# Load-paced weight folds with wide query folds, and a latent attention layer scaled behind its values

**Trace summary.** The page is one execution under the profiler, slowest core; times in us unless marked ns, Lnnn a source line. Parts: engine busy times, 40 slices in busy tenths (PEclk is TensorE's granted clock), DMA queues, the critical chain, the costliest instruction groups (busy, mean ns, idle before and its releaser), DMA issues.

```text
span 172.8 us, 3168 instructions; the slowest of 8 cores (170.0 to 172.8 us)
## 1 busy us (share of the span) xinstructions
PE 160.3 (93%) x1268; PEld 128.1 (74%) x1268; DVE 86.6 (50%) x237; ACT 58.2 (34%) x132; POOL 17.0 (10%) x45
## 2 busy tenths in 40 slices
PE   7899999899999999999697999898999997999983
PEld 5576888799999999887365679896576865466681
DVE  0799900351443235952899615724646650913651
ACT  2135233311011127243788732412054022052220
POOL 1283001500000000010000003003000202000010
PEclk9999999958999999999999999999999999999999
DMA  5899999999999998175000000000000000000000
GB/s 61 248 287 315 336 339 353 333 342 358 308 338 326 270 372 290 40 224 207 2 4 0 2 0 4 0 0 0 4 0 4 0 0 0 4 0 0 4 0 30
DMA packets 6813, 23.35 MB, mean 135 GB/s; under 512 B 1016, under 2 KB 2768, under 8 KB 6032
## 3 DMA queue, kind: packets, MB, share of 16 engines
q1 hardware_dynamic: 6800, 23.16, 41.8%
HBM read 23.03 MB, written 0.13 MB: 134 GB/s over the span
## 4 chain that ended last, share of the span: by engine, by line
PE 78%; DVE 8%; ACT 4%; DMA 3%; issue 3%; POOL 2%; SPq 1%; DVEq 0%; ACTq 0%; POOLq 0%
PE PS L1125 14%; PE PS L1138 6%; PE PS L1387 6%; PE PS L1065 6%; PE PS L1057 3%; PE PS L1285 3%; DMA less<-in_rope 3%; PE PS L1358 3%; PE PS L1013 2%; PE PS L1219 2%; PE PS L1235 2%; PE PS L1208 2%; PE PS L1186 2%; PE PS L1403 2%; PE PS L1412 2%
## 5 line engine op out<-in xcount | busy, mean ns | idle before, releaser
L1125 PEld LDWEIGHTS PS<-XT,WE 128*128 128x128 f32 x200 | 25.8, 209 | 0.3
L1125 PE MATMUL PS<-XT,WE 128*128 128x128 f32 x200 | 26.1, 293 | 0.0
L1065 PE MATMUL PS<-ones 128*128 128x128 f32 x130 | 22.6, 312 | 1.1 <-DVE absum L668 1.1
L1065 PEld LDWEIGHTS PS<-ones 128*128 128x128 f32 x130 | 19.2, 216 | 4.7 <-issue 3.5
L421 ACT ACTIVATE WE<-PS 128x512 f32<-128x512 f32 (+4 forms) x22 | 9.8, 449 | 25.6 <-PE PS L1369 11.2
L355 POOL TENSOR_TENSOR RS<-MV,eps 128x1 f32<-128x1 f32 x8 | 1.8, 228 | 127.7 <-DVE MV L634 127.7
L790 DVE TENSOR_REDUCE arena<-PS 128x4 f32<-128x1024 f32 x8 | 9.2, 1217 | 7.1 <-PE PS L1358 7.1
L752 DVE SCALAR_TENSOR_TENSOR gated<-early,PS 128x512 f32<-128x512 f32 (+2 forms) x7 | 4.4, 631 | 15.7 <-ACT early L487 11.8
L1138 PE MATMUL PS<-WE,early 128*128 128x256 f32 x50 | 12.0, 383 | 0.0
L487 ACT ACTIVATE early<-PS 128x512 f32<-128x512 f32 (+2 forms) x7 | 3.9, 553 | 21.7 <-PE PS L1125 21.7
L1387 PE MATMUL PS<-WE,arena 32*128 32x128 f32 x128 | 10.9, 296 | 0.0
(11 more groups left out here) (220 smaller groups left out, 254.7 us busy)
## 6 DMA issues: line engine op xcount, KB each, us to landing
WE<-in_experts SPq DMA_DIRECT2D x5, 1536.0 KB, 29.1
arena<-in_out SPq DMA_DIRECT2D x4, 640.0 KB, 20.6
arena<-in_mix SPq DMA_DIRECT2D x4, 576.0 KB, 10.1
arena<-in_wq SPq DMA_DIRECT2D x4, 512.0 KB, 13.1
arena<-in_w SPq DMA_DIRECT2D x1, 1408.0 KB, 26.7
WE<-in_experts SPq DMA_DIRECT2D x1, 1152.0 KB, 16.6
WE<-in_experts SPq DMA_DIRECT2D x1, 768.0 KB, 29.7
arena<-in_w3T SPq DMA_DIRECT2D x1, 640.0 KB, 28.4
```

Of the source, the lines that this page charges most:

```text
L1065: mm(PS[:, bank, 0:P], ones[:, :], ones[:, :], start=True, stop=True)
L1125: last = mm(PS[:, bank, f * P:(f + 1) * P], w[:, c, f * P:(f + 1) * P], XT[:, c, :], start=c == 0, stop=c == 1)
```

**Timings so far.**

| what | value |
|---|---|
| time, median of 3 runs | 174.84 us |
| profiled execution, its own time | 174.9 us |
| profiled execution, span of the slowest core (core 1) | 172.8 us |
| spans of the eight cores | 170.0 to 172.8 us |
| TensorE matmul busy | 160.3 us (93%) |
| VectorE, ScalarE busy | 86.6, 58.2 us |
| mean granted clock of core 1 | 0.980 |
| bytes moved by DMA | 23.35 MB |

**Task.**

```python
# reference(), layers 0 and 1 (layers 2 and 3 follow in the same manner)
x = x + tanh(g_xattn[0]) * L0_xattn(ctx_512, layernorm(x), Wq, Wk, gamma)   # a graph from ctx
x = x + tanh(g_ffn[0])   * L0_ffn(layernorm(x), ...)      # 16 experts, top 6, and a shared one
x = x + tanh(g_xattn[1]) * L1_xattn(layernorm(x), ctx_512, ...)
x = x + tanh(g_ffn[1])   * L1_ffn(layernorm(x), w1, w2, w3)   # weights quantised to -1, 0, 1

# L0_xattn: sim = Q K^T summed over heads; keep the 76 largest of each row, sigmoid, symmetrise
A = sigmoid(sim) * (sim >= 76th largest of the row)
out = (1 - gamma) * h + gamma * (A + A^T) / 2

# L1_xattn: 16 heads over a latent kv of 64 columns
q_hk = (h @ Wq.T).reshape(b, s, 16, 128)
q_big = einsum('bshk,hkq->bshq', q_hk, w_kc_q)            # q: 192
kv = kv_c * cos + rotate_half(kv_c) * sin                 # 64 columns
q_r = einsum('bshq,hqr->bhsr', q_big, W_qr)               # r: 64
k_r = einsum('bld,hdr->bhlr', kv, W_kr)
attn = softmax(einsum('bhsr,bhlr->bhsl', q_r, k_r))
ctx_c = einsum('bhsl,bld->bhsd', attn, kv)
out = einsum('bhsd,hkd->bshk', ctx_c, w_kc_kv).reshape(b, s, 2048) @ Wo.T
```

**Change tried.** The front's loads, folds and drains are put in a new order: query folds are made by rows and transposed, key folds give 128 output rows each, the graph transposes stand ahead of the last query fold. The first ternary weights are loaded ahead of the last two expert groups. In the latent layer the exponents stay unscaled, their sums come from matmuls with ones, and queries are made for one item at a time.

```diff
 # order of the banks (a bank is filled and drained once for each entry)
-    v = [[((6, 0)[n % 2], ("latent", "v", n))] for n in range(ITEMS)]
+    v = [[((6, 1)[n % 2], ("latent", "v", n))] for n in range(ITEMS)]
+    q = [[((6, 5)[n % 2], ("latent", "q", n))] for n in range(ITEMS)]
...
 # SyncE: loads
             sp.dma_start(start[:, :], a["start"]).then_inc(context_loaded, 16)
-            sp.dma_start(X[:, :], a["x"]).then_inc(first_loaded, 16)
-            sp.dma_start(gates[:, :], a["gates"]).then_inc(first_loaded, 16)
-            sp.dma_start(rope, a["rope"]).then_inc(rope_loaded, 16)
-            sp.dma_start(ident[:, :], a["ident"]).then_inc(ident_loaded, 16)
-            sp.dma_start(wkr1, a["wkr1"]).then_inc(keys_loaded, 16)
-            for n in range(4):
-                sp.dma_start(mix1[n], a["mix1"][n]).then_inc(mix_loaded[n], 16)
-                if n:
-                    query_weights(n - 1)
-            query_weights(3)
+            mixing_weights(0)
+            query_weights(0)
+            mixing_weights(1)
+            query_weights(1)
+            sp.dma_start(wkr1, a["wkr1"]).then_inc(keys_loaded, 16)
+            for n in (2, 3):
+                mixing_weights(n)
+                query_weights(n)
...
-            for g in range(NG - 1):
+            for g in range(NG - 2):
                 experts(g)
             wait_filled(sp, "fold", "mixed", 3)
             sp.wait_ge(pool_pads, 2)
             sp.dma_start(w12[:, :, 0:H1], a["w12"]).then_inc(up_loaded, 16)
-            experts(NG - 1)
+            for g in (NG - 2, NG - 1):
+                experts(g)
 # ScalarE: x, ident, gates and rope are loaded by its queue
+            act.dma_start(X[:, :], a["x"]).then_inc(x_loaded, 16)
+            act.dma_start(ident[:, :], a["ident"]).then_inc(ident_loaded, 16)
+            act.dma_start(gates[:, :], a["gates"]).then_inc(gates_loaded, 16)
+            act.dma_start(rope, a["rope"]).then_inc(rope_loaded, 16)
...
 # ScalarE: the abs sums of w12 one expert group earlier; no sums with the exponents
-                if g == NG - 2:
+                if g == NG - 3:
                     act.wait_ge(up_loaded, 16)
                     weight_sum(0, w12[:, 0:2, :])
                     weight_sum(1, w12[:, 2:4, :])
...
                         last = act.activation(PR[:, n, k * S:(k + 1) * S], PS[:, bank, i * S:(i + 1) * S], ACT.Exp,
-                                              bias=NM[:, n, k:k + 1], scale=RS[:, :],
-                                              accum_out=DEN[:, n, k:k + 1])
+                                              bias=NM[:, n, k:k + 1], scale=RS[:, :])
...
 # VectorE: scale(n) goes, the values are scaled as they are drained
-            def scale(n):
-                link(inverse("latent", n))
-                rows = PR[:, n, :].rearrange("p (k s) -> p k s", k=HG)
-                dve.tensor_tensor(rows, rows, DEN[:, n, :].unsqueeze(2).to_broadcast([P, HG, S]), ALU.mult) \
-                    .then_inc(probs_ready, 1)
+            def latent_values_out(n):
+                bank = wait_filled(dve, "latent", "v", n)
+                link(dve.reciprocal(gated[:, 0:2 * P], PS[:, bank, 2 * P:4 * P]))
+                dve.tensor_tensor(OT[:, n % 2, :], PS[:, bank, 0:2 * P], gated[:, 0:2 * P], ALU.mult) \
+                    .then_inc(drained[bank], 1)
...
 # VectorE: in the expert loop; also signs(2) before maxima(0), and fold-out drains 2 and 3
-            thresholds(0, 0, 2)
-            signs(0)
+                if g == NG - 2:
+                    thresholds(0, 0, 2)
+                    signs(0)
...
 # TensorE
             def fold_keys(n):
-                bank = begin("fold", "keys", n)
-                for h in range(4):
-                    rows, at = DC * (h % 2), (h // 2) * S
-                    last = mm(PS[rows:rows + DC, bank, at:at + S], wkr1[rows:rows + DC, 2 * n + h // 2, :], kvT[rows:rows + DC, :],
-                              start=True, stop=True)
-                end(last, "fold", "keys", n)
+                banks = [begin("fold", "keys", 2 * n + r) for r in range(2)]
+                for q in range(2):
+                    for r in range(2):
+                        rows = slice(r * DC, (r + 1) * DC)
+                        last = mm(PS[:, banks[r], q * S:(q + 1) * S], wkr1[rows, 2 * n + q, :], kvT[rows, :],
+                                  start=True, stop=True)
+                        if q == 1:
+                            end(last, "fold", "keys", 2 * n + r)
...
                 for h in range(4):
-                    for c in range(2):
-                        last = mm(PS[:, bank, c * D + h * DC:c * D + (h + 1) * DC],
-                                  wq1[:, 4 * n + h, c * P:(c + 1) * P], CQ[:, 4 * n + h, :], start=True, stop=True)
+                    rows, i = slice(DC * (h % 2), DC * (h % 2 + 1)), h // 2
+                    last = mm(PS[rows, bank, i * D:(i + 1) * D], CQ[:, 4 * n + h, :], wq1[:, 4 * n + h, :],
+                              start=True, stop=True)
                 end(last, "fold", "query", n)
+            def fold_turned(n):
+                wait_drained(pe, "fold", "query", n)
+                bank = begin("fold", "turned", n)
+                for c in range(2):
+                    for i in range(2):
+                        at = (2 * c + i) * P
+                        last = pe.transpose(PS[:, bank, at:at + P], GT[:, i, c * P:(c + 1) * P], ident[:, :])
+                end(last, "fold", "turned", n)
...
+            def half_busy(count, bank):
+                for _ in range(count):
+                    mm(PS[:, bank, 0:P], ones[DC:, :], ones[DC:, :], start=True, stop=True)
...
-            for n in range(4):
-                fold_keys(n)
-            keep_busy(2, 6)
-            fold_mixed(0)
-            for n in range(1, 4):
-                fold_mixed(n)
-                fold_mix(n - 1)
-                keep_busy(2, 6)
-                fold_query(n - 1)
+            # mixed(0), mix(0), kr, query(0), mixed(1), turned(0), mix(1), query(1) come before this,
+            # with one or two keep_busy between them
+            pe.wait_ge(keys_loaded, 16)
+            wait_drained(pe, "kr", 0)
+            fold_keys(0)
+            fold_mixed(2)
+            fold_turned(1)
+            keep_busy(1, 6)
+            fold_mix(2)
+            keep_busy(1, 6)
+            fold_query(2)
+            keep_busy(1, 6)
+            fold_mixed(3)
+            fold_turned(2)
+            keep_busy(1, 6)
             fold_mix(3)
+            fold_keys(1)
             for i in range(2):
                 wait_drained(pe, "sim", i)
             bank = begin("graph", 0)
...
             fold_query(3)
+            keep_busy(3, FREE)
+            fold_turned(3)
+            keep_busy(4, FREE)
             turn("moe")
...
             def latent_turned(n):
                 banks = [begin("latent", f"t{t}", n) for t in range(2)]
-                keep_busy(2, banks[0])
-                pe.wait_ge(probs_ready, n + 1)
+                wait_drained(pe, "latent", "s0", n)
+                wait_drained(pe, "latent", "s1", n)
...
+                for sums in range(2):
+                    for t in range(2):
+                        for e in range(2):
+                            at = n * 512 + e * 2 * P
+                            last = mm(PS[e * DC:(e + 1) * DC, bank, sums * 2 * P:(sums + 1) * 2 * P],
+                                      ones[:, 0:DC] if sums else VV[:, t, :], PT[:, t, at:at + 2 * P],
+                                      start=t == 0, stop=t == 1, skip_group_check=True)
...
             latent_queries(0)
             latent_queries(1)
             latent_scores(0)
+            latent_queries(2)
+            latent_scores(1)
+            latent_queries(3)
             fold_out(0)
-            latent_scores(1)
+            latent_scores(2)
+            latent_turned(0)
             fold_out(1)
-            latent_turned(0)
-            latent_scores(2)
+            latent_scores(3)
+            latent_turned(1)
             fold_out(2)
             latent_values(0)
-            latent_scores(3)
-            latent_turned(1)
-            fold_out(3)
+            latent_turned(2)
             latent_output(0)
             latent_values(1)
-            latent_turned(2)
+            fold_out(3)
             latent_output(1)
             latent_turned(3)
             latent_values(2)
+            latent_output(2)
             latent_values(3)
-            latent_output(2)
             latent_output(3)
```

More of the change, by code:

```diff
@@ L58, in latent_fills @@
     t = [[(4 + x, ("latent", f"t{x}", n)) for x in range(2)] for n in range(ITEMS)]
-    v = [[((6, 0)[n % 2], ("latent", "v", n))] for n in range(ITEMS)]
-    order = s[0] + s[1] + [(6, ("fold", "out", 1))] + t[0] + s[2] + [(7, ("fold", "out", 2))]
-    order += v[0] + s[3] + t[1] + [(7, ("fold", "out", 3))] + v[1] + t[2] + t[3] + v[2] + v[3]
-    return order + [(7, ("latent", "y", 0))]
```

(175 more changed lines are left out.)

25 lines of the change are left out of this document (12 added, 13 removed).

**Predicted.** TensorE was taken to set the end nearly everywhere, with loads capping the front's gain at 8 to 10 us. 174.8 - 8.8 (front and experts) - 1.2 (latent layer) = 164.8 us, range 161.8 to 169.0.

**After the run.** Change in run time: +7.5%.

The changed kernel takes 187.41 us (187.24 to 187.69, four runs) against 174.50 us for the kernel before on the same chip: a ratio of 1.0755, 95% interval 1.069 to 1.082. It is 12.9 us slower where 10 us faster was forecast. In the last two experiments cores 0 to 3 ran longer and at a lower clock in the kernel before as well, so those two times have no interval and what is compared is read on cores 4 to 7.

A forecast was written before the change was run, and what follows sets the result against it.

The forecast's parts named there:

- the front and the expert layer 8.8 us shorter: Front through layer-3 key and value matmuls: earlier start plus fuller clock count 9.4 us, loads cap it, 8.8 taken.
- the latent layer 1.2 us shorter: Latent layer: waits and eight fillers go, matmuls of sums and reciprocals are added; net gain about 1.2 us.
- a reciprocal in each drain adds half a microsecond at the tail: Latent layer, drains of the values: the added reciprocals cost half a microsecond at the tail.
- its rival: Front: load waits lower TensorE's clock from about 8 us, folds take up to twice as long; 176 us, slower 0.04.
- a plain gain of 2.6 us: Latent layer: eight fillers that stood before the transposes, 2.6 us, go.
- The wait for the first exponents and their scale: Latent layer: TensorE's waits of about 2.7 us, mostly for the first exponents and their scale, go.
- the 3.5 forecast: Latent layer: sums by ones double the value matmuls, 4.1 us more over 32 entries, about 3.5 in place.
- graph near 23.5: Front: folds follow weights as they land; graph near 23.5 us, first expert matmul near 28.5 instead of 35.28.
- the 1.35 assumed: Front: a query fold of four matmuls plus four transposes takes about 1.35 us instead of 1.97; four save 2.5.
- the last query fold no longer stood ahead of the graph: Front: the new order moves the last query fold from ahead of the graph, part of the earlier start.
- cap the gain at 8 to 10 us: Weight loads: 15.8 MB up to the sixth expert group put the layer-3 matmuls' end at 65 to 67, not 74.9.
- the 2.6 forecast: First expert group, 5.31 us at half clock: fillers cover the normalisation, so 2.6 us come back.

The follow-up runs named there:

- the last two experiments: Fillers in the changed kernel's latent waits: 188.44 us; fillers ahead of the first mixing fold, on the kernel with rope load moved: 189.56 us; before 179.09.

**Why the prediction was wrong.**

The forecast had the front and the expert layer 8.8 us shorter and the latent layer 1.2 us shorter. They came out 2.4 us and 10.6 us longer.

**Main cause of the measured outcome.** The new latent layer puts a slow drain between each item's value matmuls and the output matmuls that read its result, and TensorE's order has little to do in between: one other step for the first two items, nothing for the last two. The drain takes a reciprocal of 128x256 sums (1.757 us) and a multiply (0.42 us), and TensorE stands idle 1.34, 1.55, 2.41 and 2.41 us at the four outputs, 7.7 us in all. The latent stretch, from the end of the layer-3 value matmuls to the first ternary matmul, grew from 35.8 to 46.4 us. Three runs show it from different sides. With the reciprocal replaced by a copy of the same size the kernel took 180.5 us instead of 187.4. With all reciprocals kept and each output put one item later it took 180.5 too. With the whole latent layer as it was before it took 178.0, so 9.4 of the 12.9 us are this part.

**The reciprocal's price.** The prediction said "a reciprocal in each drain adds half a microsecond at the tail". This is the step that failed most. No row of before held a reciprocal of that size (the ones there had a few elements for each partition), so its price was a guess from other operations of VectorE. It came to 1.76 us, four times, and three of the four were on the chain of waits that ended last. The Trainium skill, "VectorE: DVE Perf Modes", in "First, the fixed hardware budget", says that VectorE's reciprocal is an iterative divide with a repeat count of 8. The trace agrees that it is no one-pass operation: 1.757 us against 0.42 for a copy of the same tile.

**Not only the length, but the place.** The prediction added times of engines and did not follow the new order of one item: values, drain, output, with at most one other step in between. Before, the value matmuls of the last two items stood together ahead of the last two outputs, and the drain was a 0.385 us copy on ScalarE.

**The clock.** The forecast had a lower clock only as its rival, in the front. It fell in the latent layer: the granted clock was 0.50 (1.2 GHz) from about 106 us to 118 us with a gap, after TensorE's two waits of 2.41 us. Fillers in those waits brought the latent stretch to 42.6 us, 3.7 us less than the mean of the changed kernel, with the clock at 1.00 and all reciprocals kept. Not all of that is new. Before, the clock fell after the 1.7 us wait for the first exponents on six of the eight cores, as on core 2 of the kernel before:

```profile
82.50 1.88 PE L1186 MATMUL PS<-ident,WE 128*128 128x128 f32 x8 [1.70 <-DVE WE L803]
```

On core 0, at full clock, the same eight entries took 1.09 us, and the whole stretch 34.5 us against the mean of 35.8. So of the 10.6 us by which the stretch grew, the clock is 3.7 less 1.3, about a quarter; at full clock on both sides it grew from 34.5 to 42.6 us. The change had also taken out the eight fillers ahead of the transposes, which the prediction counted as a plain gain of 2.6 us. The Trainium skill, "TensorE: Matmul & The Clock Gate", Part 1, says that a gate sets the array's clock by how busy it has been; the kernel with fillers in its waits agrees, at 1.00 where the changed kernel had 0.50.

**What was right there.** The wait for the first exponents and their scale went away, and the matmuls of the sums took 3.6 us, close to the 3.5 forecast. They are a part of the 2.8 us that stayed over before when the reciprocal was a copy. On cores at full clock the traces of that kernel and of before (37.3 and 34.5 us) differ by 3.6 us more for the value matmuls with their sums, 2.6 us less for the fillers, 0.45 us more idle time and 1.3 us spread over queries, transposes and outputs. In the idle time is a new wait of 0.67 us ahead of the centring: it fills the bank of the layer's output, which VectorE has to drain first, where before the two had different banks. No run took the sums out or moved the bank.

**The front: "graph near 23.5".** The prediction let the folds start as their weights land and put the graph transposes near 23.5 us and the first expert matmul near 28.5. This is the second step that failed; they started at 31.3 and 37.0 us, against 29.5 and 34.2 before. The figure was put down from the landing of the weights and never summed. The folds ahead of the graph, with their fillers and drain waits, last 18.1 us even when TensorE's clock is whole and the rope tables are there, measured with fillers ahead of the first fold and the rope tables loaded ahead of the weights. From 8.6 us, where the first mixing fold started in the changed kernel, that ends at 26.7. The early start was no gain by itself: before, TensorE stood in the same work from 8.5 us on (mean of the cores), with the transposes and folds of the keys first, and needed 21.0 us to the graph. A query fold with its transposes took 1.67 us (1.08 and 0.59) instead of the 1.35 assumed, so the four save 1.2 us, not 2.5; the key folds took 2.1 us, as forecast. The prediction also claimed that the last query fold no longer stood ahead of the graph. It stood behind it before as well.

**What came on top in the front.** From the first fold to the graph the changed kernel needs 22.7 us (31.3 - 8.6), 4.6 more than those 18.1. Moving the rope tables ahead of the weights, where they had landed at 12.3 us on the slowest core instead of 7.2, brought the end of the layer-3 matmuls from 74.5 to 72.9 us, though the time only from 187.4 to 186.6. With the tables there, the way from the first fold to the graph was 19.9 us on cores 4 to 7, and holding the clock by fillers shortened it by another 1.8 us, but the folds then started 2.0 us later.

**The normalisation behind the graph.** From the graph transposes to the first expert matmul it is 5.7 us instead of 4.7. VectorE's normalisation, 0.41 us before, took 1.51 us. GpSimd's memsets of the padded buffers wait for the last query fold, which now fills in less time than it did, and they fall on it. VectorE and GpSimd in the changed kernel, then in the kernel before:

```profile
33.99 1.51 DVE L658 TENSOR_SCALAR XN<-X,MV,RS 128x256 f32<-128x256 f32 x1 [1.02 <-POOL RS L361]
```

```profile
33.91 0.53 POOL L401 MEMSET arena<- 128x512 f32 x1
34.37 0.53 POOL L402 MEMSET arena<- 128x512 f32 x1
34.83 0.52 POOL L403 MEMSET arena<- 128x512 f32 x1
```

```profile
32.81 0.41 DVE L642 TENSOR_SCALAR XN<-X,MV,RS 128x256 f32<-128x256 f32 x1 [1.02 <-POOL RS L356]
```

```profile
33.12 0.57 POOL L396 MEMSET arena<- 128x512 f32 x1 [0.34 <-PE PS L1057]
```

The normalisation ends at 35.50, 0.15 us behind the third memset; before, it had begun 0.3 us ahead of the memsets. The Trainium skill, "SBUF — State Buffer", section "SBUF: two separate sides", says that the two engines share a pair of ports, held for a whole instruction by the one that has it. With 1.51 us for 0.41 beside the memsets the trace agrees that VectorE stood back; it shows no turn for VectorE between the three of them. No run moved the memsets, so this cause is argued, not shown.

**The loads as a cap.** The prediction had the weight loads cap the gain at 8 to 10 us. That never came into play: no group of expert matmuls waited for its weights. The first expert group, which the prediction had seen at half clock, came back by 2.4 us, close to the 2.6 forecast: its 24 entries took 2.92 us instead of 5.31, at full clock. But that price was read from before's slowest core. From the first expert matmul to the end of the layer-3 matmuls six of the eight cores of before already took 37.5 us, as after; that core took 39.8.

**What to carry to other kernels.**

Price each new operation from a row with its shape and its operation; without one, take a range, and ask what the end would be at its upper bound if the operation is on the chain once for each item. On an engine that works in order, put the next item's matmuls between a producer and the matmul that reads its drained result: that alone was worth 6.9 us here, as much as making the drain cheap. Take the mean of all cores for a stage, not the slowest core of one trace.

**What the runs showed of the hardware.**

- A reciprocal of 128x256 float32 out of PSUM took 1.757 us on VectorE; a copy or a multiply of that tile 0.42 us.
- Two waits of 2.41 us on TensorE were followed by matmuls at a granted clock of 0.50, and the lower clock outlived them: the centring behind the layer took 5.37 us, against 2.81 us where the waits were filled. A single wait of 1.7 us was followed by the lower clock on six cores of the kernel before and not on the other two; waits of 1.90 and 1.34 us, in the kernel with the outputs one item later, were followed by it on none.
- Matmuls can run at half rate where the record reads full clock. In the kernel with the rope tables loaded ahead of the weights, the first folds of core 0 took 1.12 us for eight entries, against 0.66 with fillers ahead of them, and its windows read 1.00 all the same:

```profile
8.00:12.00 4.00, 1.44 (x12) 1.11 (x14) 3.93 (x17) 0.30 (x2) 3.56 (x13) 1.00 0.99 304
12.00:16.00 4.00, 4.00 (x25) 3.01 (x22) 4.00 (x19) 1.15 (x3) 2.60 (x3) 1.00 0.99 322
```

- 256 KB of rope tables, fourth on ScalarE's queue, landed 10.16 us after their issue, beside 2.2 MB of weights that SyncE's queue issued from 1.3 to 3.7 us; in one queue ahead of the weights they took 4.79 us in the kernel before and 4.8 to 6.3 us in the changed kernel with its loads so ordered.
